# Sorted expert stages: one register word per pair, token casts on ScalarE, blocks fetched further ahead of giving back

### Which function is being tuned?

```python
# layer 0: top 2 of 8 experts, width 128 -> 512 -> 128; 2 x 1024 tokens
x = x + 0.5 * ffn0(layernorm(x))
...
h = gelu(einsum('ecd,edf->ecf', xe, W1) + b1[:, None, :])
ye = einsum('ecf,efd->ecd', h, W2) + b2[:, None, :]
out = ye[idx1, pos1] * (w1 * keep1)[:, None] + ye[idx2, pos2] * (w2 * keep2)[:, None]
# layer 1: top 1 of 8 experts, on xn2 = layernorm(x) * ln2_g + ln2_b, beside a dense residual FFN
he = gelu(einsum('etd,edf->etf', xe, W1) + b1[:, None, :])
ye = einsum('etf,efd->etd', he, W2) + b2[:, None, :]
moe_out = einsum('te,etd->td', oh, ye) * gate_val
```

### What does the change do?

The table now holds one word per pair, `expert * 16 + block`; offsets are worked out from it by register arithmetic, and each engine keeps the register until it needs the second offset. ScalarE reads the turned block from PSUM and writes the high part (in layer 1 the scaled and shifted token block, which VectorE still casts); VectorE waits for it. In `row_order` two more pairs are looked ahead for fetches that come before a give-back.

```diff
@@ class Sorted, row_order
-            hurry = fetched < self.turned(given + EXPERTS)
+            hurry = fetched < self.turned(given + EXPERTS + 2)
@@ helpers
+BLOCKS = 16
+        def load_pair(engine, st, p):
+            return engine.value_load(pair_views(st)["pair"][0:1, p:p + 1], min_val=0, max_val=EXPERTS * BLOCKS - 1)
+        def column_of(st, pair):
+            return (pair & (st.blocks - 1)) << (st.width.bit_length() - 1)
+        def expert_of(pair):
+            return (pair & (BLOCKS * (EXPERTS - 1))) << 6
@@ TensorE, pair_up and pair_down
-                at = pe.value_load(v["column"][0:1, p:p + 1], min_val=0, max_val=(st.blocks - 1) * w)
+                pair = load_pair(pe, st, p)
+                at = column_of(st, pair)
...
-                at = pe.value_load(v["expert_at"][0:1, p:p + 1], min_val=0, max_val=(EXPERTS - 1) * 2 * FFN)
+                at = expert_of(pair)
@@ ScalarE
+            def take_high(st, b):
+                v, w, item = pair_views(st), st.width, token_items[st.name, b]
+                bank = pV[item % 2][:, 0:w]
+                act.wait_ge(v_ready, item + 1)
+                if st.layer:
+                    g, beta = (vec[:, VEC[name]:VEC[name] + 1] for name in ("ln2_g", "ln2_b"))
+                    if b >= 2:
+                        act.wait_ge(x_split, n.xs + st.dense + b - 1)
+                    act.activation(v["turned"][b % 2], bank, ACT.Identity, scale=g, bias=beta).then_inc(token_high, 1)
+                else:
+                    act.activation(v["XS"][0][:, b * w:(b + 1) * w], bank, ACT.Copy).then_inc(token_high, 1)
...
@@ ScalarE, by_expert
+                for b in range(AHEAD):
+                    take_high(st, b)
                 for p in range(st.pairs):
...
+                    for b in range(st.turned(p - 1), st.turned(p)):
+                        take_high(st, b)
@@ VectorE, places
-                dve.tensor_scalar(v["expert_at"], v["expert"], 2.0 * FFN, None, ALU.mult)
-                dve.tensor_scalar(v["column"], v["block"], float(st.width), None, ALU.mult).then_inc(table_ready, 1)
+                dve.scalar_tensor_tensor(v["pair"], v["expert"], float(BLOCKS), v["block"], ALU.mult, ALU.add).then_inc(table_ready, 1)
@@ VectorE, take_tokens
+                dve.wait_ge(token_high, n.highs)
                 if st.layer:
                     held = v["turned"][b % 2]
-                    dve.tensor_scalar(held, bank[:, 0:w], g, beta, ALU.mult, ALU.add).then_inc(v_free, 1)
-                    dve.wait_ge(v_free, n.v + 2)
+                    dve.sem_inc(v_free, 1)
                     link(dve.tensor_copy(high, held))
                     dve.tensor_tensor(low, held, high.bitcast(F32), ALU.subtract).then_inc(x_split, 1)
                 else:
-                    link(dve.tensor_copy(high, bank[:, 0:w]))
                     dve.tensor_tensor(low, bank[:, 0:w], high.bitcast(F32), ALU.subtract).then_inc(v_free, 1)
@@ VectorE, pair_weights returns its register; add_pair takes it
-                at = dve.value_load(v["column"][0:1, p:p + 1], min_val=0, max_val=(st.blocks - 1) * st.width)
+                at = column_of(st, pair)
```

More of the change, by code:

```diff
@@ L111, in __init__ @@
         self.layer, self.tiles, self.width = layer, tiles, width
+        self.name = (layer, len(tiles))
         self.choices = 1 if layer else 2
@@ L298 @@
     parts = stored = s_in = step = var = std = gate = gexp = bias1 = slot = 0
-    pairs = rows_in_sum = resident = token_quads = kept = diag = 0
+    highs = pairs = rows_in_sum = resident = token_quads = kept = diag = 0
     def __init__(self):
@@ L529, in pair_views @@
             v["place"], v["low_bits"], v["high_bits"] = (few[:, at:at + st.rows].bitcast(I32) for at in (138, 170, 202))
-            v["expert_at"], v["column"] = (ids[:, at:at + n].bitcast(I32) for at in (0, 24))
+            v["pair"] = ids[:, 0:n].bitcast(I32)
             v["to_row"], v["from_row"] = (ids[:, at:at + st.rows].bitcast(I32) for at in (48, 80))
@@ L617, in build @@
         hot_ready, tile_high_ready, lane_high_ready = sem("hot_ready"), sem("tile_high_ready"), sem("lane_high_ready")
+        token_high = sem("token_high")
         ids_ready, keep_ready, keep_taken, diag_ready = sem("ids_ready"), sem("keep_ready"), sem("keep_taken"), sem("diag_ready")
@@ L723, in token_rows_of @@
             return token_dram[quad[0] * P:(quad[-1] + 1) * P, :].rearrange("(t p) c -> p t c", p=P)
+        def load_pair(engine, st, p):
[4 more added lines that the diff above has]
+            return (pair & (BLOCKS * (EXPERTS - 1))) << 6
+        token_items = {}
         def at_index(column):
@@ L1339, in turn_tokens @@
                 pe.wait_ge(token_in[k], 16 * n.tokens[k])
+                token_items[st.name, b] = n.v
                 bank = v_bank()
@@ L1363, in pair_up, with pair_down @@
                     ins.then_inc(h_ready, 1)
-            def pair_down(st, p, u):
-                v = pair_views(st)
-                at = pe.value_load(v["expert_at"][0:1, p:p + 1], min_val=0, max_val=(EXPERTS - 1) * 2 * FFN)
+                return pair
+            def pair_down(st, p, u, pair):
+                at = expert_of(pair)
                 pe.wait_ge(gelu_done, FC * u + 2 * FC)
@@ L1444, in by_expert @@
                     turn_tokens(st, b)
+                pair = None
                 for p in range(st.pairs):
-                    pair_up(st, p, base + p)
+                    last, pair = pair, pair_up(st, p, base + p)
                     for b in range(st.turned(p - 1), st.turned(p)):
@@ L1450, in by_expert @@
                     if p:
-                        pair_down(st, p - 1, base + p - 1)
-                pair_down(st, st.pairs - 1, base + st.pairs - 1)
+                        pair_down(st, p - 1, base + p - 1, last)
+                pair_down(st, st.pairs - 1, base + st.pairs - 1, pair)
                 if st.dense:
@@ L1910, in norm_turn @@
                     act.sem_inc(xt_ready, 1)
+            def take_high(st, b):
[9 more added lines that the diff above has]
+                    act.activation(v["XS"][0][:, b * w:(b + 1) * w], bank, ACT.Copy).then_inc(token_high, 1)
+                if b == st.blocks - 1:
+                    n.xs += st.dense + st.blocks
             def lane_high(st):
@@ L2376, in pair_weights @@
             def pair_weights(st, p, u):
-                at = dve.value_load(pair_views(st)["expert_at"][0:1, p:p + 1], min_val=0, max_val=(EXPERTS - 1) * 2 * FFN)
+                pair = load_pair(dve, st, p)
+                at = expert_of(pair)
                 if p < EXPERTS:
@@ L2388, in take_tokens @@
                 bank = v_take()
+                n.highs += 1
                 high, low = (v["XS"][m][:, b * w:(b + 1) * w] for m in range(2))
+                dve.wait_ge(token_high, n.highs)
                 if st.layer:
                     held = v["turned"][b % 2]
-                    g, beta = (vec[:, VEC[name]:VEC[name] + 1] for name in ("ln2_g", "ln2_b"))
-                    dve.tensor_scalar(held, bank[:, 0:w], g, beta, ALU.mult, ALU.add).then_inc(v_free, 1)
-                    dve.wait_ge(v_free, n.v + 2)
+                    dve.sem_inc(v_free, 1)
                     link(dve.tensor_copy(high, held))
@@ L2401, in take_tokens, with add_pair @@
                     dve.sem_inc(x_split, 1)
-            def add_pair(st, p, u):
+            def add_pair(st, p, u, pair):
                 v = pair_views(st)
-                at = dve.value_load(v["column"][0:1, p:p + 1], min_val=0, max_val=(st.blocks - 1) * st.width)
+                at = column_of(st, pair)
                 dve.wait_ge(y_done, u + 3)
@@ L2434, in by_expert @@
                 base = n.u + st.head
-                pair_weights(st, 0, base - 1)
+                pairs = [pair_weights(st, 0, base - 1)]
                 pair_biases(st)
@@ L2448, in by_expert @@
                     if p + 1 < st.pairs:
-                        pair_weights(st, p + 1, base + p)
+                        pairs.append(pair_weights(st, p + 1, base + p))
                     for b in range(st.turned(p - 1), st.turned(p)):
@@ L2453, in by_expert @@
                     if p:
-                        add_pair(st, p - 1, base + p - 1)
+                        add_pair(st, p - 1, base + p - 1, pairs[p - 1])
                 if st.dense:
@@ L2458, in by_expert @@
                     split_into(0, rW1)
-                add_pair(st, st.pairs - 1, base + st.pairs - 1)
+                add_pair(st, st.pairs - 1, base + st.pairs - 1, pairs[-1])
                 if st.dense:
```

### What did one profiled run look like?

One profiled execution on the slowest core, in us unless ns is written; L12 is line 12 of the kernel. 1 busy time (PEld: TensorE's weight loads), 2 busy tenths in 40 slices (PEclk: granted clock), 3 DMA queues, 4 the chain that ended last, 5 costly groups with the idle time before them and its releaser, 6 DMA issues.

```text
span 1229.4 us, 25410 instructions; the slowest of 8 cores (1195.6 to 1229.4 us)
## 1 busy us (share of the span) xinstructions
PE 943.6 (77%) x9861; PEld 601.6 (49%) x9861; DVE 773.6 (63%) x1569; ACT 556.4 (45%) x852; POOL 283.8 (23%) x480
## 2 busy tenths in 40 slices
PE   3477888797898999963895399999867956963869
PEld 3367775343444554452883022222256834641448
DVE  3855436878777877556644788888066465545844
ACT  2123364365554555631343077777732412421763
POOL 2343462486510100303144000000002311100100
PEclk9788898798999999975897589999867977956979
DMA  7310021221111110140002311110040024103113
GB/s 215 92 34 25 31 72 36 38 30 25 26 19 29 24 21 15 37 120 27 10 31 73 40 24 19 15 16 1 2 137 18 18 81 125 32 1 101 36 53 108
DMA packets 61783, 57.06 MB, mean 46 GB/s; under 512 B 11009, under 2 KB 45922, under 8 KB 61666
## 3 DMA queue, kind: packets, MB, share of 16 engines
q1 hardware_dynamic: 56354, 44.74, 15.9%
q0 software_dynamic: 3584, 7.35, 2.0%
q10 hardware_dynamic: 1728, 3.34, 0.9%
HBM read 33.38 MB, written 11.21 MB: 36 GB/s over the span
## 4 chain that ended last, share of the span: by engine, by line
PE 47%; DVE 29%; ACT 6%; SPq 5%; issue 5%; DMA 5%; another core or an unknown queue 1%; POOL 1%; DVEq 1%; ACTq 0%; POOLq 0%
DVE negmax L2691 15%; PE pO L1710 8%; PE pO L1377 6%; PE banks L1675 5%; PE banks L1361 5%; PE banks L1653 5%; PE pO L1724 2%; SPq L742 2%; PE banks L1633 2%; DMA QS<-max_rows 2%; PE pO L1230 2%; PE pO L1513 1%; PE banks L1500 1%; DVE XN L2167 1%
## 5 line engine op out<-in xcount | busy, mean ns | idle before, releaser
L2691 DVE TENSOR_REDUCE negmax<-banks 128x2 f32<-128x1024 f32 (+4 forms) x384 | 396.7, 1064 | 116.8 <-PE banks L1653 64.2
L2058 ACT ACTIVATE XN<-banks 128x1024 f32<-128x1024 f32 x160 | 163.4, 1026 | 95.5 <-PE banks L1633 58.7
L1653 PE MATMUL banks<-KS,QS 48*128 48x512 bf16 x704 | 134.8, 393 | 54.3 <-DVE negmax L2691 26.2
L1979 ACT ACTIVATE hidden<-banks,prod 128x256 f32<-128x256 f32 x196 | 79.7, 475 | 185.5 <-PE banks L1361 133.2
L1675 PE MATMUL banks<-QS,KS 51*128 51x512 bf16 (+3 forms) x768 | 123.7, 353 | 31.3 <-DVE negmax L2691 22.5
L1653 PEld LDWEIGHTS banks<-KS,QS 48*128 48x128 bf16 x704 | 33.7, 95 | 165.6 <-issue 103.6
L1361 PE MATMUL banks<-XSS,W1S 128*128 x436 | 93.5, 316 | 27.6 <-DVE W1S L2562 15.6
L2058 ACT ACTIVATE PT<-banks 128x1024 f32<-128x1024 f32 x80 | 82.0, 1025 | 49.9 <-PE banks L1633 29.7
L2058 ACT ACTIVATE PT_more<-banks 128x1024 f32<-128x1024 f32 x80 | 82.0, 1025 | 49.1 <-PE banks L1633 29.2
L1377 PE MATMUL pO<-W_all,hidden 128*128 x784 | 102.4, 287 | 2.4 <-issue 1.6
L1710 PE MATMUL pO<-XN,VJ 128*32 128x256 f32 (+1 forms) x1472 | 103.4, 360 | 0.4 <-ACT XN L2058 0.3
(11 more groups left out here) (327 smaller groups left out, 1548.0 us busy)
## 6 DMA issues: line engine op xcount, KB each, us to landing
W_all<-in_L_ffn_W_dram SPq DMA_DIRECT2D x48, 256.0 KB, 6.3
WR<-in_L_ffn_W_dram SPq DMA_DIRECT2D x16, 256.0 KB, 3.0
YB<-sorted_dram SPq DMA_DIRECT2D x14, 256.0 KB, 5.1
k_stack_dram<-Kp ACTq DMA_DIRECT2D x12, 272.0 KB, 4.6
KS<-k_stack_dram SPq DMA_DIRECT2D x28, 102.0 KB
KS<-Kp SPq DMA_DIRECT2D x52, 51.0 KB
QS<-Qp SPq DMA_DIRECT2D x50, 48.0 KB
token_dram<-XN SPq DMA_DIRECT2D x8, 256.0 KB, 5.3
```

Source lines behind the costliest of these rows:

```text
L1653: ins = pe.matmul(o[:, 0:w], Q[:, t * P:(t + 1) * P], K[:, WIN + at:WIN + at + w], start=True, stop=not last, skip_group_check=True)
L1979: act.activation(hidden[n.u % 2][:, c, 0:st.width], pU[c][:, 0:st.width], ACT.Gelu, bias=v["bias"][:, c, p:p + 1]).then_inc(gelu_done, 1)
L2058: act.activation(PT[at % PT_RING], pair.rearrange("p h f -> p (h f)"), ACT.Exp, scale=SCALE).then_inc(exp_done, 1)
L2691: dve.tensor_reduce(dst, src, AX_X, ALU.max, negate=True).then_inc(a_free, 1)
```

### What were the times without the change?

| what | value |
|---|---|
| median of 3 runs | 1231.71 us (1226.93 to 1234.89) |
| profiled execution | 1231.25 us |
| its span, slowest core | 1229.4 us |
| spans of cores 0 to 3 | 1219.0 to 1229.4 us |
| spans of cores 4 to 7 | 1195.6 to 1204.2 us |
| mean granted TensorE clock, slowest core | 0.858 |
| busy: PE, DVE, ACT, POOL | 77%, 63%, 45%, 23% |
| pair loop of the first stage | about 56 to 173 us |

### What did the forecast say?

The first expert stage was taken as bound by VectorE in its first twelve pairs and by gather order after up-product 10. Savings of 14, 4, 1 and 0 us sum to about 19, taken as 18: 1213.5 us, range 1204 to 1224.

### Did it help?

Run time went down by 1.3%.

The changed kernel took 1214.7 us (median of 4 runs, 1211.83 to 1221.39), the kernel before beside it 1233.3 us (4 runs, 1226.93 to 1242.36). The ratio is 0.9868, 95% interval 0.9822 to 0.9914, so it is faster by 1.3% (0.9 to 1.8%), or 16.3 us by the ratio.

A forecast was written before the change was run, and what follows sets the result against it.

The forecast's parts named there:

- The forecast for these two pairs, 14 us less: First expert stage, two pairs after up-product 10: fetching blocks further ahead cuts 21.3 us to about 7, 14 us less.
- 4 us were forecast for pairs 4 to 10: First expert stage: cast moved to ScalarE and one register load dropped turn VectorE-bound pairs TensorE-bound, 4 us less.
- The smaller stages, 1 us together: Two smaller expert stages: blocks all fetched before any give-back, so only cast and load savings count, about 1 us together.
- TensorE's second register load, 0: Pair loops: TensorE's own saved register load is hidden behind its queue, so it gains 0.
- The slower ending: ScalarE waits for late turns with GELUs behind, 0.5 us on each of 28 blocks, gather waits stay: about 1243 us, chance 0.03.
- a later wait might take over: Whole sum: reason for taking 18 us instead of the summed 19 us.

### Why was the prediction right, and where it was off?

Two ways of counting are used here. The pair loop of the first expert stage works through 23 pairs of a token block and an expert. For each, TensorE does an up-product, turns a new block where one is due, and does a down-product; VectorE then adds the result. "Up-product 10" is that of pair 10, and "add 8 to add 10" is the time from VectorE's add of pair 8 to its add of pair 10. Undisturbed cores are the four of the quicker die in each profiled run.

**The main cause.** The larger part of the gain came because two gathers no longer stand behind give-backs on GpSimd's in-order queue. Before, block 14 was fetched after block 0 had been given back, and block 15 after block 2; TensorE needed each right after an up-product. With the order alone changed, the two pairs there (add 8 to add 10) went from 19.1 to 19.7 us down to 7.6 us on undisturbed cores and the kernel to a ratio of 0.9905 (0.9867 to 0.9943); with all but the order changed they stayed at 18.1 to 19.6 us and the ratio was 0.9938. The whole change has 0.9868. The quicker die alone says the same: over the runs behind the ratios its span was 1201.5 us before, 1188.2 with the order alone, 1192.4 with all but the order and 1181.9 with both.

**The forecast for these two pairs, 14 us less: right.** It was counted from the start of up-product 10 to the start of up-product 12, 21.3 us on the slowest core, with 7 for what would be left. Counted in this way, undisturbed cores took 20.2 to 20.9 us before and 6.9 after, 13.4 to 14.0 less. By VectorE's adds the same two pairs gained 12.2 to 12.8 us. The mechanism was as said: give-back, then fetch, then turn. The prediction spoke of blocks fetched three pairs further ahead; the change looks two pairs further. That moves the fetch of block 14 ahead of the give-back of block 0 and that of block 15 ahead of the give-back of block 1, which is what the forecast needed.

Part of this gain is TensorE's clock. Here are the busy times and the granted clock in equal stretches (columns: stretch and its length, PE, PEld, DVE, ACT, POOL busy, clock, DMA share, GB/s), core 5 before, first the whole stretch and then the first down-product after a wait:

```profile
97.00:118.00 21.00, 11.70 (x69) 10.31 (x68) 7.19 (x17) 4.52 (x12) 9.95 (x10) 0.74 0.10 32
105.80:109.50 3.70, 3.70 (x17) 3.70 (x18) 0.71 (x2) 0.00 (x0) 0.09 (x1) 0.50 0.05 18
```

and core 3 after:

```profile
97.00:118.00 21.00, 21.00 (x185) 21.00 (x184) 13.29 (x32) 10.01 (x27) 13.81 (x15) 1.00 0.14 46
```

The granted clock was 0.74 over the stretch before and 1.00 after. TensorE had idled for 3.1 us ahead of the turn, and in the down-product behind it the clock was 0.50, the level of 1.2 GHz. After the two waits the 16 matmuls down took 3.79 and 3.48 us instead of 1.79, so 3.7 us of the gain are these matmuls at the level of 2.4 GHz instead of 1.2 (granted clock 0.50 in the first, 0.56 in the second). The prediction had this inside its 21.3 us without naming it. The Trainium skill, "TensorE: Matmul & The Clock Gate", Part 1, names the same two levels, 1.2 GHz for an array that has idled and 2.4 GHz for a busy one. By that rule, the trace agrees.

**VectorE bound the other early pairs, and 4 us were forecast for pairs 4 to 10: about right.** Add 0 to add 8 went from 33.3 to 29.4 us. From up-product 4 to up-product 10, the pairs that the prediction named, it was 23.0 to 25.2 us before and 20.9 after, 2.1 to 4.3 less. The sum behind it was too simple, though. It took cast and register load as two savings that make a pair TensorE's together, while either alone brings half of it or more: 30.5 us with only the load gone, 31.3 with only the cast gone. The page of the Trainium skill titled "DMA: Bandwidth & Descriptors", Latency and other measured facts, gives a floor of about 600 ns for a `tensor_load`. The trace does not bear that out for this load of one word: its record lasts 0.30 to 0.31 us, half of it, and the measurement decides. The load costs VectorE more than its record, as about 0.95 us pass from the last split to the add that needs the register.

**The smaller stages, 1 us together: a little more.** The one over 8 tiles gave 1.6 us (52.6 to 51.0), the layer 1 stage 0.1 (35.7 to 35.6): at 3.2 us for each of its 11 pairs it already ran at TensorE's own pace.

**TensorE's second register load, 0: right.** With it put back, the last ten pairs took 31.3 us instead of 31.2.

**The slower ending did not come.** It needed ScalarE to stand waiting for a late turn with GELUs behind it. With the new order the turns are not late, and the chain of waits on the undisturbed cores has no ScalarE in it from 84 to 124 us. With the old order and the casts on ScalarE the two pairs were not longer either (18.1 to 19.6 us against 19.1 to 19.7). The time given for it, 1243 us, does not follow from its terms: 28 blocks at 0.5 us are 14 us, which would make 1245.7.

**The sum.** Predicted were 18 us and 1213.5 us. From one profiled run to the other the quicker die gained 18.2, the metric 16.3 by the ratio, and the measured median is 1214.7. The step that is missing is the die: the slower die sets the metric, and on it the first stage gained only about 11 us (add 0 to add 22: 95.7 to 98.7 us before, 82.5 to 90.2 after). In the two pairs of the late gathers it went from 19.5 to 20.0 us down to 9.8 to 10.6 and not to 6.9. What made up the other 5 us of the metric's gain is not shown, so that the total came so near is in part luck. That a later wait might take over was said; that it would be one of a slower die was not.

### What carries over to other kernels?

Where one in-order queue both feeds a loop and drains it, read the drain's condition. A give-back that waits for work done, put ahead of a fetch that the next work needs, makes that fetch wait for the work too, and a faster engine elsewhere only reaches the wait sooner. Ask of each fetch what stands ahead of it and what that waits for, not how much time the queue has: with one pair looked further ahead instead of two, one wait (add 8 to add 9) stayed at 6.6 to 8.0 us and the next (add 9 to add 10) fell from 11.7 or more to 3.6 to 5.0 us. When two costs lie on the same engine and the next bound is 10% away, price them together against that bound, since each alone may bring half of what both bring together, or more.

### What did the runs show of the hardware?

An indirect DMA of 128 rows of 512 bytes held GpSimd for 0.94 to 1.29 us (median 0.97) with 0.27 to 0.31 us before the next. On the chains read here a gather landed 2.3 to 2.6 us after its start (median of all gathers 2.5); the time on GpSimd lies inside this. The Trainium skill, "DMA: Bandwidth & Descriptors", Anatomy of one DMA, fits 2.0 us plus the bytes at 436 GB/s for GpSimd's path. For 64 KB that is, as an estimate, 2.15 us; the trace is a little above it.

On the slower die ScalarE and VectorE show waits that the quicker one does not have. From the timeline of core 5 after the change, in the part of the stage that TensorE bounds elsewhere:

```profile
139.97 0.47 ACT L2018 ACTIVATE hidden<-banks,prod 128x256 f32<-128x256 f32 x1 [1.06 <-PE banks L1380]
...
149.48 0.61 DVE L2454 SCALAR_TENSOR_TENSOR YA<-pO,prod,YA 128x128 f32 x2 [3.30 <-remote]
```

There the ten pairs from add 12 on took 34.2 and 35.5 us on cores 4 and 5 against 31.2 on cores 0 to 3, at a granted clock of 1.00 (core 5, 125 to 168 us). In the profiled run of the kernel before it was cores 0 to 3 that showed this, with 33.3 to 35.0 us. What delays these instructions is not in the profile. It puts the first line down to the pair's up-product, whose last matmul had started at 138.39 and took 0.28 us, and calls the releaser of the second another core or an unknown queue. It stays open.
